# Three small multiplications by the mean matrix on TensorE behind each of the first seven steps of an attention block's opening

## The diff under test

`keep_clock` takes the bank as an argument. Behind the scores and the projections of each of the steps 0 to 6 TensorE gets three more calls of the multiplication, into bank 3; ahead of the first of them it waits until ScalarE has read the last mean square that stood in bank 3. Nothing reads what they write. The two earlier calls still write to bank 7.

```diff
+WARM_BETWEEN = 3
+WARM_STEPS = (0, 1, 2, 3, 4, 5, 6)
...
-            def keep_clock(n):
+            def keep_clock(n, to):
                 for _ in range(n):
-                    nc.tensor.matmul(bank[:, 7, 0:C], mean_w[:, :], mean_w[:, :], start=True, stop=True)
+                    nc.tensor.matmul(bank[:, to, 0:C], mean_w[:, :], mean_w[:, :], start=True, stop=True)
...
-            keep_clock(WARM[0])
+            keep_clock(WARM[0], 7)
...
-            keep_clock(WARM[1])
+            keep_clock(WARM[1], 7)
...
                     if p == PRE_V[e - 1]:
                         values(e - 1)
+                if p in WARM_STEPS:
+                    if p == WARM_STEPS[0]:
+                        pe.wait_ge(s_inv, 5)
+                    keep_clock(WARM_BETWEEN, 3)
                 if u == LAG:
                     zero_outputs()
```

## What the kernel has to compute

```python
def _adaln(x, c, norm_w, scale_w, scale_b, shift_w, shift_b):
    sc = jax.nn.silu(c)
    shift = sc @ shift_w.T + shift_b
    scale = jnp.clip(sc @ scale_w.T + scale_b + 1.0, 0.1, 10.0)
    norm = jnp.maximum(jnp.linalg.norm(x, axis=-1, keepdims=True) * x.shape[-1] ** (-0.5), EPS)
    return x / norm * norm_w * scale[:, None, :] + shift[:, None, :]

def _attention(x, attention_mask, qkv_w, proj_w, proj_b):
    q, k, v = ...                        # x @ qkv_w.T, by heads
    attn = jnp.einsum('bhnd,bhmd->bhnm', q, k) * HEAD_DIM ** (-0.5)
    attn = jnp.where(attention_mask[:, None, None, :] == 0, -jnp.inf, attn)
    attn = jnp.where(jnp.all(attn == -jnp.inf, axis=-1, keepdims=True), 0.0, attn)
    out = jnp.einsum('bhnm,bhmd->bhnd', jax.nn.softmax(attn, axis=-1), v)
    return out.transpose(0, 2, 1, 3).reshape(B, N, C) @ proj_w.T + proj_b

def _mlp(x, w1, b1, w2, b2):
    x1, x2 = jnp.split(x @ w1.T + b1, 2, axis=-1)
    return jax.nn.silu(x1) * x2 @ w2.T + b2

x = x + _attention(_adaln(x, ...), mask, qkv_w, proj_w, proj_b)
x = x + _mlp(_adaln(x, ...), w1, b1, w2, b2)
```

## The kernel as it stood

| | before |
|---|---|
| median of three runs | 171.65 us (170.91 to 171.70) |
| span of the profiled execution | 171.6 us |
| TensorE (PE) busy | 150.7 us, 88% |
| VectorE (DVE) busy | 141.4 us, 82% |
| ScalarE (ACT) busy | 133.4 us, 78% |
| GpSimd (POOL) busy | 83.4 us, 49% |
| chain that ended last, by engine | PE 43%, DVE 17%, ACT 15%, issue 12%, POOL 6%, DMA 5% |

### One profiled run, no edit

The page is one execution under the profiler, slowest core; times in us unless marked ns, Lnnn a source line. Parts: engine busy times, 40 slices in busy tenths (PEclk is TensorE's granted clock), DMA queues, the critical chain, the costliest instruction groups (busy, mean ns, idle before and its releaser), DMA issues.

```text
span 171.6 us, 3688 instructions
## 1 busy us (share of the span) xinstructions
PE 150.7 (88%) x1312; PEld 76.3 (44%) x1312; DVE 141.4 (82%) x236; ACT 133.4 (78%) x249; POOL 83.4 (49%) x135
## 2 busy tenths in 40 slices
PE   7878769979979899899979899888789999998992
PEld 7654235523433344333323333332225876785870
DVE  8776997776989999977999887994653999968992
ACT  8489873795879799977999978999779774797640
POOL 8339948246528344554437541226200474536660
PEclk9999995796999999999999999999999999999999
DMA  4867461527302263722022021030120210010103
GB/s 113 188 251 223 131 184 36 155 72 209 102 0 69 65 173 112 209 74 63 0 69 63 6 75 49 8 101 27 63 61 0 83 43 2 0 61 0 61 4 122
DMA packets 15336, 14.28 MB, mean 83 GB/s; under 512 B 2718, under 2 KB 14422, under 8 KB 15318
## 3 DMA queue, kind: packets, MB, share of 16 engines
q1 hardware_dynamic: 13910, 13.12, 25.5%
q0 software_dynamic: 1408, 0.93, 2.1%
HBM read 4.34 MB, written 3.15 MB: 44 GB/s over the span
## 4 chain that ended last, share of the span: by engine, by line
PE 43%; DVE 17%; ACT 15%; issue 12%; POOL 6%; DMA 5%; SPq 0%; DVEq 0%; POOLq 0%; ACTq 0%
PE bank L722 11%; ACT p_exp L1016 11%; PE bank L635 8%; DVE neg_max L1165 7%; POOL gated_lo L538 5%; PE bank L701 5%; DMA q_stack<-max_rows 4%; PE bank L607 2%; PE bank L593 2%; PE bank L666 2%; PE bank L675 2%; PE bank L772 2%; PE bank L582 1%; DVE k_stack L1075 1%; PE bank L773 1%
## 5 line engine op out<-in xcount | busy, mean ns | idle before, releaser
L1165 DVE TENSOR_REDUCE neg_max<-bank 128x2 f32<-128x512 f32 x128 | 81.7, 686 | 10.3 <-PE bank L635 9.7
L1016 ACT ACTIVATE p_exp<-bank 128x512 f32<-128x512 f32 x128 | 69.2, 594 | 11.9 <-PE bank L701 10.9
L722 PE MATMUL bank<-p_exp,v_all 128*25 128x256 f32 x512 | 41.2, 396 | 0.5
L635 PE MATMUL bank<-k_stack,q_stack 62*128 62x256 bf16 x256 | 26.2, 282 | 7.1 <-DVE neg_max L1165 4.7
L538 POOL TENSOR_TENSOR gated_lo<-rs,gated_hi 128x512 fp32r<-128x512 f32 x14 | 18.4, 1312 | 26.4 <-ACT gated_hi L1045 25.0
L701 PE MATMUL bank<-q_stack,k_stack 64*128 64x256 bf16 x256 | 25.4, 273 | 5.4 <-ACT p_exp L1016 4.4
L515 POOL DMA_DIRECT2D q_stack<-max_rows x32 | 17.7, 555 | 20.5 <-ACT max_rows L965 15.7
L635 PEld LDWEIGHTS bank<-k_stack,q_stack 62*128 62x128 bf16 x256 | 8.4, 95 | 33.9 <-DVE neg_max L1165 29.4
L701 PEld LDWEIGHTS bank<-q_stack,k_stack 64*128 64x128 bf16 x256 | 11.3, 96 | 13.8 <-ACT p_exp L1016 7.8
L722 PEld LDWEIGHTS bank<-p_exp,v_all 128*25 128x25 f32 x512 | 9.5, 102 | 15.8 <-issue 8.1
L499 POOL CAST max_parts<-neg_max 128x16 bf16<-128x16 f32 x16 | 3.1, 196 | 26.2 <-DVE neg_max L1165 26.2
(11 more groups left out here) (116 smaller groups left out, 223.3 us busy)
## 6 DMA issues: line engine op xcount, KB each, us to landing
q_stack<-parts SPq DMA_DIRECT2D x18, 128.0 KB
k_stack<-parts SPq DMA_DIRECT2D x18, 128.0 KB
o_rows<-o_sb SPq DMA_DIRECT2D x8, 256.0 KB, 2.1
o_den<-o_rows SPq DMA_DIRECT2D x8, 128.0 KB, 3.2
o_num<-o_rows SPq DMA_DIRECT2D x8, 128.0 KB, 3.1
out_t<-o_num SPq DMA_DIRECT2D x8, 128.0 KB, 1.9
back<-back_w SPq DMA_DIRECT2D x1, 832.0 KB, 9.0
x_sb<-x_t SPq DMA_DIRECT2D x3, 256.0 KB, 7.0
```

Of the source, the lines that this page charges most:

```text
L635: mm = nc.tensor.matmul(scores[r][:, t * N:(t + 1) * N], q_stack[rows, c % STACKS, g, at + t * 128:at + (t + 1) * 128], k_stack[rows, c % ...
L722: mm = nc.tensor.matmul(bank[32 * j:32 * j + V_WINDOW, 6 + b % 2, half * N:(half + 1) * N], v_all[:, b, t, :, :].rearrange("p h w -> p (h ...
L1016: nc.scalar.activation(p_exp[:, u % 4, par, :, :], bank[:, RING + v % RING, :].rearrange("p (t q) -> p t q", t=KT), ACT.Exp, scale=D ** -0 ...
L1165: nc.vector.tensor_reduce(out=neg_max[:, k % 2, :, par, g], in_=bank[:, n % RING, :].rearrange("p (t k) -> p t k", t=KT), axis=AX.X, op=AL ...
```

## Timing with the edit

Slower: a run takes 0.91% more time than it did.

The changed kernel took 172.71 us (median of 11 runs, 171.66 to 176.04), the kernel before 170.94 us (median of 11 runs, 169.75 to 171.83). The ratio is 1.0091, with a 95% interval of 1.0052 to 1.0130: slower by 0.9%, about 1.6 us.

The account below looks back on a forecast made before the run. VectorE's maxima bound the opening to step 4, then TensorE at half clock to step 8. Adding 2.2 us and giving back 2.9 us nets 0.7 us, plus half of 1.5 us later: 170.3 us, range 168.7 to 172.8 us.

Parts of the forecast that it names:

- The clock falls near 26 us in the kernel before: From step 5 to step 8 TensorE is the chain, at a granted clock of 0.50, after many waits for VectorE.
- The base of the sum: The time before, 171.65 us, from which the expected gain was taken to reach 170.3 us.
- The groups restore the clock and give back 2.9 us where it falls: Steps 5 to 8: values give back 0.9 us, keys 1.0 us, scores and part of the last value block about 1.0 us.
- The groups add 2.2 us to the path: Groups of steps 0 to 4 delay the scores of step 5 by about 0.75 us; those of steps 5 and 6 add 1.5 us.
- What is gained or lost at step 8 passes to the end: The net 0.7 us gained at step 8 should reach the end, as TensorE leads the chain behind it.
- Work that arrives earlier at 40 us may escape the second slow stretch, worth 1.5 us: Behind step 8, work arriving 0.7 us earlier may escape the slow stretch at 40 us; half of 1.5 us was counted.
- The strongest way to the other side: Clock still falls near 26 us, groups of steps 5 and 6 cost 1.5 us each: about 175.4 us; slower had chance 0.20.

Follow-up runs that it names:

- second profile of before: The kernel before, unchanged, timed and profiled again as the first repeat: 170.42 us, ratio 0.9988 (0.9949 to 1.0028).
- fourth profile of before: The kernel before, unchanged, profiled once more as the third repeat: 170.56 us.

## Looking back

### Why the prediction was wrong

The prediction was 170.3 us, faster, in a range of 168.7 to 172.8 us. Measured were 172.71 against 170.94 us, slower by 0.9% (0.5% to 1.3%). That the measured time lies just inside the range is no merit of the working: the direction was wrong. The main cause is the groups' own time on TensorE's chain, in a kernel whose clock mostly does not fall in the opening: there is a cost and mostly nothing to set against it. In the profiled executions that kept the clock, the time from the scores of step 0 to those of step 8 (called steps 0 to 8 below) was 13.74 us before and 15.17 us after, 1.43 us more. With only the groups of steps 5 and 6 it was 1.08 us more, with only those of steps 0 to 4 it was 0.36 us more. The loss of the whole kernel grows with the groups: a ratio of 0.998 with one multiplication in a group, 1.009 with three, 1.034 with six. How the 1.43 us become the 1.6 us of the whole kernel is not shown (point 5).

Point by point:

1. *The clock falls near 26 us in the kernel before.* This is the step that failed. It was read from one profiled execution and taken for what every execution does. Of five profiled executions of the same kernel, one fell there (16.50 us for steps 0 to 8), one fell earlier, at 20 us, where VectorE paces the steps (14.92 us), and three kept the clock through the opening (13.74, 13.74, 13.75 us). The waits for VectorE were the same up to where the clock fell; the 0.92 us ahead of step 5 stand in four of the five, and only one of the four fell there. So the waits alone don't decide it. Against the five the groups' 15.17 us gain 1.33 us once and lose 0.25 us once and 1.42 to 1.43 us three times. The start tells more than the waits: the two that fell in the opening had begun the scores of step 0 at 16.62 and 16.69 us, the three others at 17.54 to 18.77 us. The Trainium skill, in "TensorE: Matmul & The Clock Gate", section "What's actually happening", says that the activity behind the gate is judged in periods that don't start with the kernel, and calls the number of slow multiplications at a kernel's start "run-variable". The traces agree for the start: twelve instructions of multiplications by the mean matrix at about 8 us took 1.50, 2.77, 1.50, 2.77 and 2.47 us in the five profiles; that the later falls vary in the same way is what these five show, at 26, at 20 or none in the opening.

2. *The base of the sum.* The gain was subtracted from the median of 171.65 us, although it had been read in another, slower execution. The profiled ones show the device time 1.8 to 1.9 us above the span (171.66 for 169.8, 171.68 for 169.9, 170.9 for 169.1 us). The profiled execution of before, with a span of 171.6 us and a mean clock of 0.970, thus took about 173.4 us by this estimate, above all 11 runs of before in the comparison (169.75 to 171.83 us). The median already was a time in which most of that loss did not occur.

3. *The groups restore the clock and give back 2.9 us where it falls.* Right for the execution in which it was read: values 1.16 instead of 2.07 us, keys 1.12 instead of 2.08 us, and the fall was worth 16.50 - 13.74 = 2.76 us. The groups don't keep the clock in every execution: two of the 11 of the changed kernel had a mean clock of 0.97 (175.16 and 176.04 us). Where it fell in those was not profiled.

4. *The groups add 2.2 us to the path.* Too high, as to a term that was mis-sized: 1.43 us was measured. The groups of steps 0 to 4 delayed the scores of step 5 by about 0.35 us instead of 0.75, and the groups of steps 5 and 6 cost 1.08 us together instead of 1.5. A group is 0.67 us in the chain of waits, since the next work begins before its last part ends, and without the groups there was still a wait of 0.18 us ahead of step 7 to fill.

5. *What is gained or lost at step 8 passes to the end.* This failed too, and it was taken without a reason but that TensorE leads the chain. From the scores of step 8 to the transposition of maxima of step 16 the changed kernel took 14.36 us; the two profiles of before without a fall there took 15.33 and 15.16 us, as TensorE waited 0.88 and 0.79 us in them for the rows of maxima that come by DMA. So, counted from step 0, the changed kernel was only 0.46 us later at step 16 than the unfallen second profile of before (29.53 against 29.07 us). From there to the end of the span it took 123.6 us, the five of before 121.9 to 122.3 us: TensorE waited 2.1 us for rows by DMA there, in the five of before 0 to 0.4 us. The waits from 32 to 128 us for these rows (us in total, times, longest), in the second profile of before, where 0.9 of the 1.1 us lie ahead of step 16, and in the one after:

```profile
PE bank L701 <- DMA q_stack<-max_rows: 1.1, 2, 0.9
PE bank L703 <- DMA q_stack<-max_rows: 2.1, 3, 1.1
```

   That 1.43 us at step 8 and 1.6 us of the whole kernel lie so close is therefore in part chance. Whether the groups bring the later waits, or they are scatter of the DMA, stays open; with groups of six they were 0.8 us, and the whole span behind step 0 was 5.3 to 5.5 us longer than in the three of before that kept the clock in the opening, against 6.1 us at step 8.

6. *Work that arrives earlier at 40 us may escape the second slow stretch, worth 1.5 us.* In the execution in which it was read, this fall stretched the way from the scores of step 8 to the transposition of step 16 to 16.45 us, 1.1 to 1.3 us above the two without a fall. It is absent after, but one profile doesn't show that earlier work escaped it. A shorter fall at 38 to 41 us was seen in two other profiles of before, at 15.61 and 15.71 us; that is only 0.3 to 0.6 us above the two without, because in the unfallen ones TensorE waits later for the maxima's rows instead. The line with that wait, from the timeline of the unfallen second profile of before:

```profile
47.07 0.39 PE L701 MATMUL bank<-q_stack,k_stack 64*128 64x256 bf16 x4 [0.88 <-DMA q_stack<-max_rows]
```

7. *The strongest way to the other side* was a fall of the clock in spite of the groups, at 175.4 us. The median came in the opposite way: no fall to mend and no gain to set against the cost. This rival was not named.

That the length of the groups is what costs was tried in both directions. Six multiplications in a group instead of three took 176.41 us (4 executions, ratio to before 1.0335) and made steps 0 to 8 longer by another 4.70 us, 0.22 us for each further multiplication. One in a group took 171.57 us (ratio 0.9979, 0.9930 to 1.0028) and added 0.18 us to steps 0 to 8 of the kernel before.

One thing stays open. The groups of steps 0 to 4 alone cost 0.8% of the whole kernel, though only 0.36 us up to step 8. One of its two profiled executions had the clock at 0.50 from 37 to about 44 us and lost 2.7 us there; the other had no fall and took 171.51 us, no more than an execution of before that started as late (171.68 us). With this placing 7 of 12 timed executions had a mean clock below 0.985, with the groups of steps 5 and 6 alone also 7 of 12, without groups 11 of 41; but of the whole change only 3 of 11, so that such falls become more frequent is not shown. The effects of the two halves, 0.8% and 0.6%, therefore do not add up to the 0.9% of the whole, while those in the stage do.

### What to carry to other kernels

A slow stretch of the granted clock in one profile is one draw: before paying work to prevent it, profile the unchanged kernel several times and weigh the gain by how often the fall comes and whether TensorE paces the steps where it comes. Compare the profiled execution's device time, not only its span, with the timed median: where it lies above, the median doesn't hold the loss that the profile shows. Filling work is free only while it fits into a wait; where TensorE itself paces the steps, each multiplication added its own 0.22 us to the stage. How much of that reaches the end is decided by the waits behind the stage, so look there too before a gain or a loss is carried over.

### What the runs showed of the hardware that was not expected

The start of the kernel varies too, and the change, which adds work only behind it, does not touch it. The scores of step 0 began between 16.62 and 18.77 us in five executions of before. In the latest one the matmuls ran at half rate until about 13 us, while the granted clock was shown as 1.00. The second call of `keep_clock` (six multiplications) in the second profile of before, and the stretch around it:

```profile
8.44 2.77 PE L558 MATMUL bank<-mean_w 128*128 128x128 f32 x12
...
8.00:12.00 4.00, 4.00 (x17) 3.71 (x16) 0.99 (x4) 1.90 (x4) 0.00 (x0) 1.00 0.65 254
```

The multiplications take 2.77 us there and 1.50 us in the execution shown first. The durations tell the rate; the clock column did not, in this execution, until its first recorded change. In the fourth profile of before they also took 2.77 us, and there the column stood at 0.50 from 8 to 10 us. The start and the falls go together: step 0 at 16.6 to 16.7 us came with a fall in the opening (two of two executions of before), at 17.5 to 17.7 us with a short one at 38 to 41 us (two of two), at 18.77 us with none. The Trainium skill, in "TensorE: Matmul & The Clock Gate", section "Seeing it yourself", warns that the recorded clock events are not fully to be trusted. This row shows one such place, the stretch ahead of the first recorded change.
